# A decoder layer on one core: four 64x64 products for the last chunk of values in cross-attention, and another order of work where self-attention ends

## What was changed

In the cross-attention the tail's values are no longer taken in each step. A step with even number keeps its 26 exponentials on partitions 0 to 25, the odd step after it on partitions 64 to 89; in the odd step four products of 64 rows and 64 columns, one for each head of the two pairs, take the values of both tails. Those of the even step go to a PSUM bank of their own, from which VectorE adds them to that step's output; those of the odd step are accumulated in place. The values of two steps are loaded together, and the tail of `vals` is stored at the row that belongs to its step.

Where self-attention ends, the rows of the last batch (`output_rows`) are projected ahead of the queries and keys of cross step 1 and of the values of batch 2; the values are stored ahead of the normalised rows of the same batch; GpSimd loads the weights of the first two pairs in the middle of the stage; and GpSimd, not ScalarE, copies the keys' high part to `k_one`. Inside the stage `output_rows` also moves ahead. Lines of context are cut:

```diff
         x_high = Count(m.sem("x_high"), 1, 0)
-        k_high = Count(m.sem("k_high"), 3, 0)
+        k_high = Count(m.sem("k_high"), 1, 0)
+        k_copied = Count(m.sem("k_copied"), 2, 0)
         q_high = Count(m.sem("q_high"), 1, 0)
...
+            def copy_keys(g):
+
+                k_high.now(pool, g, 1)
+                for h in range(2):
+                    rows = slice(2 * DL * h, 2 * DL * h + DL)
+                    k_copied.done(pool.tensor_copy(k_one[rows, g % KVS, :], k_two[rows, g % KVS, :]))
+                    k_copied.now(pool, g, h + 1)
+
             context(0)
             inputs(1)
+            pool.wait_ge(zeroed, 6)
+            copy_keys(0)
             for p in range(N):
...
                 select(p)
+                if r % 2 == 0 and p // 2 + 1 < B * KVS:
+                    selected.now(pool, p, SU)
+                    copy_keys(p // 2 + 1)
                 if r == 2 and b and b < B:
...
                     inputs(b + 2)
+                if p + 1 == N // 2:
+                    pool.wait_ge(stored, 16 * SETUP_STORES)
+                    for s in range(2):
+                        load_pair_weights(pool, C, s, s, C["w_first"])
             pool.memset(X.nmax[:], 0.0).then_inc(X.zeroed, 1)
             pool.memset(f(X.ones_r[:]), 1.0).then_inc(X.zeroed, 1)
-            pool.wait_ge(stored, 16 * SETUP_STORES)
-            for s in range(2):
-                load_pair_weights(pool, C, s, s, C["w_first"])
...
             for b in range(B):
-                sp.dma_start(C["vals"][b, :, TAIL:P, KC - 1, :].rearrange("s p c -> p s c"),
-                             C["zero"][0:P - TAIL, 0:PAIRS, :]).then_inc(stored, 16)
+                sp.dma_start(C["vals"][b, :, :, FULL, :].rearrange("s p c -> p s c"),
+                             C["zero"][:, 0:PAIRS, :]).then_inc(stored, 16)
             for e in range(2 * E):
...
             for b in range(B):
-                x1_done.now(sp, b, NT)
-                sp.dma_start(C["x1all"][:, b, :, :], x1[:]).then_inc(x1_kept.sem, 16)
                 for c in range(FULL):
...
                                  vout[:, n % VOUTS, :].rearrange("p (s c) -> p s c", s=PAIRS)).then_inc(v_kept[n % VOUTS], 16)
+                if b + 1 < B:
+                    x1_done.now(sp, b, NT)
+                    sp.dma_start(C["x1all"][:, b, :, :], x1[:]).then_inc(x1_kept.sem, 16)
             n = B * FULL
             v_out.now(sp, B, 2)
+            sp.wait_ge(stored, 16 * SETUP_STORES)
             for b in range(B):
-                sp.dma_start(C["vals"][b, :, 0:TAIL, FULL, :].rearrange("s p c -> p s c"),
-                             vout[TAIL * b:TAIL * (b + 1), n % VOUTS, :].rearrange("p (s c) -> p s c", s=PAIRS)
-                             ).then_inc(v_kept[n % VOUTS], 16)
+                for x in range(2):
+                    sp.dma_start(C["vals"][b].rearrange("(s x) p k c -> x s p k c", x=2)[x, :, x * DH:x * DH + TAIL, FULL, :]
+                                 .rearrange("s p c -> p s c"),
+                                 vout[TAIL * b:TAIL * (b + 1), n % VOUTS, :].rearrange("p (s x c) -> p x s c", x=2, c=P)[:, x, :, :]
+                                 ).then_inc(v_kept[n % VOUTS], 16)
+            x1_done.now(sp, B - 1, NT)
+            sp.dma_start(C["x1all"][:, B - 1, :, :], x1[:]).then_inc(x1_kept.sem, 16)
...
             for k in range(VOUTS):
-                sp.wait_ge(v_kept[k], 16 * (len(range(k, B * FULL, VOUTS)) + (B if k == n % VOUTS else 0)))
+                sp.wait_ge(v_kept[k], 16 * (len(range(k, B * FULL, VOUTS)) + (2 * B if k == n % VOUTS else 0)))
...
                     row_in.now(pe, p, 2)
-                    k_high.now(pe, p // 2, 3)
+                    k_copied.now(pe, p // 2, 2)
                     if p:
...
                             y_done.now(pe, b - 1, 1)
+                            if b >= 2:
+                                v_out.now(pe, b - 2, 2 * FULL)
                         elif r == 1:
...
                 exp_done.now(pe, min((b + 1) * PB, N - 1), 2)
-                if b:
-                    v_out.now(pe, b - 1, 2 * FULL)
+                if b == B - 1:
+                    v_out.now(pe, b - 1, 2 * V_AT[1])
                 oT_done.now(pe, KVS * b + 1, 1)
...
                 lat_done.now(pe, b, NT)
+                if b == B - 1:
+                    v_out.now(pe, b - 1, 2 * FULL)
                 for t in range(NT):
...
                     max_row(p + 1)
+                    if b:
+                        output_rows(b - 1)
                     values_low(b)
                     if b >= 2:
+                        y_done.now(pe, b - 1, 1)
                         project_values(b - 2, range(V_AT[1], FULL), p)
-                    if b:
-                        output_rows(b - 1)
                 elif r == 1:
...
                 step(p)
-            project_values(B - 2, range(V_AT[1], FULL), N)
+            output_rows(B - 1)
             X.q_low.now(pe, 0, 1)
...
             X.keys(pe, C, 1, 1)
-            output_rows(B - 1)
+            y_done.now(pe, B - 1, 1)
+            project_values(B - 2, range(V_AT[1], FULL), N)
             X.q_low.now(pe, 1, 1)
...
                 k_high.done(act.activation(k_two[:, g % KVS, :], k_ps, ACT.Copy))
-                for h in range(2):
-                    rows = slice(2 * DL * h, 2 * DL * h + DL)
-                    k_high.done(act.activation(k_one[rows, g % KVS, :], k_ps[rows, :], ACT.Copy))
...
                 step(p)
+            X.high(act, 1, 1)
             values_out(B - 2, range(V_AT[1], FULL))
-            X.high(act, 1, 1)
             inputs_high(B - 1)
...
             def keys(g):
-                k_high.now(dve, g, 3)
+                k_high.now(dve, g, 1)
                 for h in range(2):
...
                     keys(p // 2 + 1)
+                    if b:
+                        sum_rows(b - 1)
                     values_low(b)
                     if b:
-                        sum_rows(b - 1)
                         moments(b - 1)
...
                 step(p)
+            sum_rows(B - 1)
             X.low(dve, 1, 1)
-            sum_rows(B - 1)
             moments(B - 1)
...
-        q_ps, den_ps, o_ps = X.q_ps, mx[0][:, 1, :], sc[1][:, 0, :]
+        q_ps, den_ps, o_ps, otail_ps = X.q_ps, mx[0][:, 1, :], sc[1][:, 0, :], sc[0][:, 1, :]
+        tails = probs[:, :, FULL, :]
+
+        def tail_rows(s):
+            return slice(s * DH, s * DH + TAIL)
...
         norm = Count(m.sem("norm"), 1, 2)
+        tail_out = Count(m.sem("tail_out"), 1, 2)
+        tail_in = Count(m.sem("tail_in"), 1, 2)
         cleared = m.sem("cleared")
...
                     load_pair_weights(sp, C, j % PAIRS, s, w_in[s])
-                o_done.before(sp, j, 1, 2)
-                sp.dma_start(v[s][:].rearrange("p k c -> p (k c)"),
-                             C["vals"].rearrange("b s p k c -> (b s) p (k c)")[bass.ds(j, 1)].rearrange("s p c -> p (s c)")
-                             ).then_inc(v_in[s], 16)
+                if s:
+                    o_done.before(sp, j, 1, 2)
+                    for x in range(2):
+                        sp.dma_start(v[x][:].rearrange("p k c -> p (k c)"),
+                                     C["vals"].rearrange("b s p k c -> (b s) p (k c)")[bass.ds(j - 1 + x, 1)]
+                                     .rearrange("s p c -> p (s c)")).then_inc(v_in[x], 16)
...
                     expd.now(pool, j, c + 1)
-                    n = P if c < KC - 1 else TAIL
+                    rows = slice(0, P) if c < FULL else tail_rows(s)
                     if c > 1:
                         summed.now(pool, j, c - 1)
-                    summed.done(pool.tensor_tensor(psum[s][0:n, :, :], probs[0:n, :, 0, :] if c == 1 else psum[s][0:n, :, :],
-                                                   probs[0:n, :, c, :], ALU.add))
+                    else:
+                        summed.before(pool, j, KC - 1)
+                    summed.done(pool.tensor_tensor(psum[s][rows, :, :], probs[rows, :, 0, :] if c == 1 else psum[s][rows, :, :],
+                                                   probs[rows, :, c, :], ALU.add))
...
         def _(pe):
-            for c in (den_done, o_done):
+            for c in (den_done, o_done, tail_out):
                 c.credit(pe)
...
-            def scores(j, s, c):
+            def scores(j, s, u, c):
...
                 if c == 0:
+                    if s == 0:
+                        tail_in.before(pe, u, 1)
                     q_low.now(pe, j, 1)
...
                     expd.now(pe, j, c - 1)
-                keys_at = slice(c * P, (c + 1) * P)
+                first_key = c * P - (s * DH if c == FULL else 0)
+                keys_at = slice(first_key, first_key + P)
                 o = sc[c % 2]
...
+            def tail_values():
+
+                for x, out in enumerate((otail_ps, o_ps)):
+                    for h in range(2):
```

(43 more changed lines are left out.)

## The computation

```python
def cross(ctx, x1):                       # (4,154,128), (4,512,128)
    kvin = concat([layer_norm(ctx), layer_norm(x1)], axis=1)       # 666 keys
    q = layer_norm(x1) @ Wq                                        # 16 heads x 64
    k, v = split(kvin @ Wkv, 2)
    return softmax(q @ k.T / 8) @ v @ Wout                         # per head
x = layernorm(x + self_attention(x))
x = layernorm(x + cross(ctx, x))
x = layernorm(x + experts(x))
```

## The kernel as it stood

| | us |
|---|---|
| median of 3 runs (lowest, highest) | 1010.5 (1007.84, 1018.47) |
| time of the profiled execution | 1006.58 |
| its span | 1004.8 |
| TensorE busy, matmuls | 841.5 (84%) |
| VectorE busy | 638.0 (63%) |
| GpSimd busy | 510.1 (51%) |
| ScalarE busy | 464.7 (46%) |

### Profiler output for the unedited kernel

The page is one execution under the profiler, slowest core; times in us unless marked ns, Lnnn a source line. Parts: engine busy times, 40 slices in busy tenths (PEclk is TensorE's granted clock), DMA queues, the critical chain, the costliest instruction groups (busy, mean ns, idle before and its releaser), DMA issues. The chain is left out here.

```text
span 1004.8 us, 16405 instructions
## 1 busy us (share of the span) xinstructions
PE 841.5 (84%) x5488; PEld 512.1 (51%) x5488; DVE 638.0 (63%) x1062; ACT 464.7 (46%) x645; POOL 510.1 (51%) x344
## 2 busy tenths in 40 slices
PE   4668888876579999999999999999999986189940
PEld 3445555544355555555555555555555434167730
DVE  1666768674438778787787877787877547212216
ACT  1454656552236465555555565646555412123210
POOL 4021211120046777768686867777686905614542
PEclk9979999998789999999999999999999998589985
DMA  6791040413331011110101010111101011123404
GB/s 212 184 204 34 15 116 5 115 36 104 86 110 53 29 51 43 35 52 26 52 26 52 26 52 26 52 37 41 52 26 42 1 43 34 50 72 90 132 22 125
DMA packets 77471, 64.47 MB, mean 64 GB/s; under 512 B 5047, under 2 KB 65583, under 8 KB 77309
## 3 DMA queue, kind: packets, MB, share of 16 engines
q1 hardware_dynamic: 71708, 56.86, 20.7%
q0 software_dynamic: 3040, 6.11, 1.9%
q10 hardware_dynamic: 2688, 1.05, 0.4%
HBM read 35.59 MB, written 27.90 MB: 63 GB/s over the span
## 5 line engine op out<-in xcount | busy, mean ns | idle before, releaser
L1182 POOL TENSOR_TENSOR psum<-psum,probsx 128x1024 f32<-128x1024 f32 (+1 forms) x128 | 313.5, 2450 | 11.1
L395 DVE TENSOR_REDUCE halves<-mx 128x2 f32<-128x668 f32 x256 | 212.4, 851 | 100.1 <-PE mx L361 97.5
L1296 ACT ACTIVATE probsx<-sc 128x1024 f32<-128x1024 f32 x192 | 196.5, 1025 | 60.5 <-PE sc L1234 50.9
L1243 PE MATMUL sc<-probsx,v 128*64 128x512 f32 x768 | 178.7, 600 | 2.1 <-ACT probsx L1296 1.3
L1182 POOL TENSOR_TENSOR psum<-probsx 128x1024 f32<-128x1024 f32 x32 | 76.6, 2395 | 118.9 <-ACT probsx L1296 118.9
L1334 DVE RECIPROCAL rdenx<-denx 128x512 f32<-128x512 f32 x32 | 107.3, 3353 | 30.1 <-ACT denx L1306 30.1
L508 POOL TENSOR_SCALAR_AFFINE_SELECT probs<-probs 128x256 f32<-128x256 f32 x64 | 26.3, 423 | 170.1 <-ACT probs L864 170.1
L1243 PEld LDWEIGHTS sc<-probsx,v 128*64 128x64 f32 x768 | 50.3, 136 | 109.0 <-issue 83.6
L361 PE MATMUL mx<-ks,qs 64*128 64x334 f32 x512 | 83.1, 342 | 4.8 <-ACTq L237 4.8
L1228 PE MATMUL sc<-qs,ks 64*128 64x512 f32 x384 | 86.4, 445 | 0.4 <-ACT probsx L1296 0.4
L1234 PE MATMUL sc<-shift,ones_r 64*128 64x512 f32 x384 | 76.5, 393 | 0.0
(11 more groups left out here) (229 smaller groups left out, 1407.9 us busy)
## 6 DMA issues: line engine op xcount, KB each, us to landing
v<-vals SPq DMA_DIRECT2D x32, 384.0 KB, 3.1
vals<-vout SPq DMA_DIRECT2D x20, 512.0 KB, 3.8
w<-wpair SPq DMA_DIRECT2D x30, 256.0 KB, 3.1
xslots<-empty SPq DMA_DIRECT2D x16, 325.0 KB
xe<-xslots SPq DMA_DIRECT2D x8, 325.0 KB, 3.1
yrows<-zero SPq DMA_DIRECT2D x4, 512.0 KB
wf<-in_L_ffn_c_fc SPq DMA_DIRECT2D x8, 256.0 KB, 3.4
wp<-in_L_ffn_c_proj SPq DMA_DIRECT2D x8, 256.0 KB, 3.8
```

What stands on the lines that cost most here:

```text
L395: self.maxed.done(dve.tensor_reduce(self.halves[:, k, t, :], self.mx[k][:, :, 0:HALF], AX_X, ALU.max, negate=True))
L1182: summed.done(pool.tensor_tensor(psum[s][0:n, :, :], probs[0:n, :, 0, :] if c == 1 else psum[s][0:n, :, :], probs[0:n, :, c, :], ALU.add))
L1243: last = pe.matmul(o_ps[h * DH:(h + 1) * DH, :], v[s][:, c, h * DH:(h + 1) * DH], probs[:, h, c, :], start=(c == 0), stop=(c == KC - 1))
L1296: expd.done(act.activation(probs[0:rows, :, c, :], sc[c % 2][0:rows, :, :], ACT.Exp, scale=CROSS_SCALE))
```

## A guess before measuring

TensorE was taken to bound the cross-attention, busy 99.83 us of 100. From 1010.5 us: less 14.9 for tails, plus 1 for stalls, less 6 for weights, 7 for rows and stores, 1 for key copies, giving 982.6; forecast 982, range 970 to 996.

## On the chip

Faster: a run takes 3.8% less time than it did.

The median fell from 1010.2 us (4 runs, 1007.84 to 1018.47) to 973.5 us (4 runs, 972.38 to 974.01). The ratio is 0.9621, with a 95% interval of 0.9566 to 0.9677; that is 36.7 us less where 28 had been forecast. The profiled execution after took 973.08 us, with a span of 971.3 us.

What follows compares the result with a forecast made beforehand.

Steps and rivals of the forecast that it cites:

- Four quadrants cost one chunk, 16 x 0.93 = 14.9 us less, 1 us of stalls: Cross-attention tails: four 64x64 products overlap, costing one 0.93 us chunk; eleven chunks per two steps instead of twelve, 14.9 us saved, 1 us new stalls.
- Key copies leaving ScalarE are worth 1 us: Self-attention: moving the copies of the keys' high part off ScalarE saves 1 us.
- The wait for the first weights goes, 6 us: Passage from self- to cross-attention: loading the first pair's weights mid-stage removes TensorE's 6.7 us wait; 6 us saved.
- Rows of the last batch ahead of other TensorE work, and stores of values no longer behind them, 7 us for both: Passage to cross-attention: other TensorE work fills the wait for normalised rows, and value stores stop queuing behind them; 7 us saved.
- The way to be slower: Cross-attention tail halves run serially, saving nothing; additions hold TensorE 24 us, passage returns only 10: about 1025 us; slower, chance 0.04.

## Looking back

### Why the prediction was right on the direction, and where its terms were off

The main cause of the outcome is work taken out of waiting chains between and ahead of the cross-attention, not the quadrants. Undone one at a time from 973.5 us, the parts cost: the key copies 8.4 us, the earlier rows inside the self-attention 7.2, the early load of the first weights 9.2, the stores of the values ahead of the last rows 6.8 (on top of the late load), the cross-attention 5.5. Together that is about 37 us, against 36.7 measured, but that they meet is partly luck: the two parts inside the self-attention make 15.6 us, where the traces show 12.4 gained up to its last step. The forecast was 982 us within 970 to 996; the measured 973.5 us lies in it, but three of its terms were off, one gain had no term, and the errors partly cancelled.

- **"Four quadrants cost one chunk, 16 x 0.93 = 14.9 us less, 1 us of stalls": the overlap held, the term was mis-sized by a factor of two or more.** That the tails' four products overlap is shown. With each product run over all 128 rows, so that only two at a time can overlap, they took 1.72 us, on quadrants 1.02, and the kernel was 7.3 us slower with them. But 0.93 us was a mean over whole runs of chunks, including what each run pays at its ends. Inside a run a chunk takes 0.86 us, so two steps shorten by 1.72. The tail then costs 1.02 us, and the chunks ahead of it and behind it 0.11 and 0.04 more, as the array goes from 128x64 to 64x64 tiles and back. With 0.12 us for the addition on VectorE and its waits, a pair of steps gains 1.72 - 1.17 - 0.12 = 0.43 us; the trace has 32.56 to 32.12, so 0.44, or 7 us in 16 pairs. The maxima products of TensorE took 3.22 us of a pair before and 3.43 after, and the score products gave 0.1 of that back. With the cross-attention put back alone the kernel took 979.0 us, 5.5 more. That is less than the stage's own 7.8 us, since the tails are now stored in eight pieces, not four, ahead of it: issuing them took 3.42 us against 2.03, and from the row of maxima to the first shift product it took 10.0 us with the change and 8.6 with the cross-attention and its four stores put back. The other 0.9 us are within what runs differ.

  The Trainium skill, TensorEngine Tiling (Array Packing), section Key Properties, says that a change of the tiling mode drains TensorE, without a figure. The trace is in keeping with that, with 0.31 us for the two changes, but it shows a delay and not what causes it. By that rule the saving would have been forecast smaller.

- **"Key copies leaving ScalarE are worth 1 us": too small by a factor of six to eight.** ScalarE's busy share of 46% hid it. The copies (1.19 us for two) stood between the keys' high part and VectorE's low part, and ahead of ScalarE's copies out of PSUM that free the banks for TensorE. With them back on ScalarE the kernel took 981.85 us, 8.4 more, and its self-attention 6.1 more by the trace. VectorE waited for these copies seven times, 8.2 us in all, where it had one wait of 0.6; and in one stretch of 52 us TensorE waited twice for ScalarE's copies out of PSUM, 3.6 us in all, where it had waited 0.7.

- **The earlier projection of the rows inside the stage was not priced at all.** The prediction spoke of the last batch only. With the earlier batches' rows put back behind other work, VectorE stood up to 3.0 us at the sum for rows that were not projected, with the next maxima queued behind it, and TensorE waited 2.7 us for those. This order alone cost 7.2 us (980.72).

- **"The wait for the first weights goes, 6 us": right in kind, somewhat small.** With the load put back to the stage's end alone the kernel took 982.67 us, 9.2 more. The wait is 6.0 us of this. Another 2.3 us lie between the first queries of the cross-attention and the turned rows, 23.4 us against 21.1: the projections after the pause ran at the lower clock level, 1.2 GHz (granted clock 0.50 in the ten us around the pause, against 1.00 in the same stretch without it).

- **"Rows of the last batch ahead of other TensorE work, and stores of values no longer behind them, 7 us for both": the sum held, by luck, on one leg.** The stores' order is worth 6.8 us. With it put back, ScalarE waits 7.0 us for one store and TensorE 6.3 behind it, and the way from the turned rows to the row of maxima takes 25.6 us against 17.3; 1.4 us of that come back at the border of the stages. The order of the last rows is worth nothing that can be seen: with the weights' load late, from the last step to the turned rows it is 31.0 us with it and 30.9 without. TensorE's wait for the normalised rows, which this was to fill, is still 4.9 us at its longest, against 5.8. The rows' sum came 2.2 us sooner, but on VectorE the low parts of the next queries and keys were put between the sum and the statistics. Whether the order is worth something with the load early was not tested.

- **The way to be slower** (the two row halves of the tail one after the other, and additions that hold up TensorE by 1.5 us each) did not happen: the addition costs about 0.12 us a pair.

Not settled: the first exponentials of the self-attention started between 37.2 and 39.5 us in the traces, whatever the kernel, so the shares of the key copies and of the earlier rows are good to about 2 us. The addition alone was not taken out; its 0.12 us are the difference of two traces.

### What to carry to other kernels

Price a matmul group that is taken out by the start-to-start time inside a run, not by busy time over count, and add what each change of tile shape costs when the new group splits a run. Where a stage is a chain of engines waiting on each other, work on an engine that is idle half of the time is not free: eight times two copies of 1.19 us together, 9.5 us of busy time, cost 6 to 8 us of the kernel's time. One operation that waits for its input while the next step's work stands behind it can cost more than it lasts: a sum of 0.69 us stood for 3.0. Look for idle time with a late producer at its end, on the engines that are not the busiest too. When an operation is moved ahead, follow its whole chain; a sum that came 2.2 us sooner gained nothing, since two operations were put ahead of the next link on VectorE.

### What the runs showed of the hardware that was not expected

- Going from 128x64 to 64x64 tiles and back cost TensorE 0.31 us. A chunk took 1.01 us ahead of the change, against 0.90 without it; the four quadrants took 1.02 us, although they started within 0.02 us of each other, against 0.86 for a chunk inside a run; and the two chunks behind took 1.86 against 1.82.
- A pause of 6.0 us cost the kernel 9.2 us. About 2.3 us of the rest went to the projections behind it, at a granted clock of 0.50 of full speed.
- Two copies of 32x512 by GpSimd took 1.27 us, by ScalarE 1.19 us. So moving them saved no engine time in all; the gain was in who no longer waited.
